# The output projection of attention as three fp32r products, its input split by ACT and POOL

## The diff under test

wo is split once, on VectorE, into a high part (rounded to fp32r) and a low part (the rest). For each tile ACT copies attnT into attnT_high as fp32r, and POOL subtracts that from attnT into attnT_low. b_project then waits for the low part and adds up three products: high by high, high by low, low by high. The new parts get places in the orders of ACT and POOL, and two projections of TensorE move behind a value tile (a_v).

```diff
@@ POOL
+                def attn_low(b, t):
+
+                    pool.wait_ge(attn_high_ready, b.at(T, t + 1))
+                    nc.gpsimd.tensor_tensor(attnT_low[t % 2][:], attnT[t % 2][:], attnT_high[t % 2][:],
+                                            ALU.subtract).then_inc(attn_low_ready, 1)
@@ POOL, run
                     if a:
                         square_low(a, 0)
                         square_low(a, 1)
+                    if b:
+                        attn_low(b, 0)
                     if n and not is_first(n) and not is_second(n):
                         add_bias(n)
+                    if b:
+                        attn_low(b, 1)
                     if a:
...
                         halve_q(a, 0)
                         halve_q(a, 1)
+                    if b:
+                        attn_low(b, 2)
                     if n:
                         norm_1(n)
...
                     if a:
                         scale_v(a)
+                    if b:
+                        attn_low(b, 3)
@@ ACT
+                def attn_high(b, t):
+
+                    act.wait_ge(attn_ready, b.at(T, t + 1))
+                    wait_for(act, wo_ready, b.at(T, t - 1))
+                    nc.scalar.activation(attnT_high[t % 2][:], attnT[t % 2][:], ACT.Copy) \
+                        .then_inc(attn_high_ready, 1)
@@ ACT, run
                     if a:
-                        for t in range(T):
-                            take_k(a, t)
+                        take_k(a, 0)
+                        take_k(a, 1)
+                    if b:
+                        attn_high(b, 0)
+                    if a:
+                        take_k(a, 2)
+                        take_k(a, 3)
...
                     if a:
                         norm_q(a, 0)
+                    if b:
+                        attn_high(b, 1)
+                    if a:
                         norm_q(a, 1)
                         take_v(a, 0)
                         take_v(a, 1)
                         take_v(a, 2)
                     if n and b:
                         rstd_1(n)
+                    if b:
+                        attn_high(b, 2)
+                    if n and b:
                         norm_1(n)
...
                     if c:
                         exp_logits(c)
+                    if b:
+                        attn_high(b, 3)
                     if n:
                         square_q(n, 0)
@@ DVE
                     dve.wait_ge(oT_ready, b.at(T, t + 1))
-                    wait_for(dve, wo_ready, b.at(T, t - 1))
+                    wait_for(dve, attn_low_ready, b.at(T, t - 1))
...
+                    nc.vector.tensor_copy(wo[0][:], wo_raw[:]).then_inc(wo_high_ready, 1)
+                    dve.wait_ge(wo_high_ready, 1)
+                    nc.vector.tensor_tensor(wo[1][:], wo_raw[:], wo[0][:], ALU.subtract).then_inc(wo_split, 1)
@@ PE
-                    pe.wait_ge(attn_ready, b.at(T, t + 1))
+                        pe.wait_ge(wo_split, 1)
+                    pe.wait_ge(attn_low_ready, b.at(T, t + 1))
                     for m in range(KH):
-                        mm = nc.tensor.matmul(tok, attnT[t % 2][:, m, :], wo[:, m, :],
-                                              start=(m == 0), stop=(m == KH - 1))
+                        for i, (x, w) in enumerate(((attnT_high, 0), (attnT_high, 1), (attnT_low, 0))):
+                            mm = nc.tensor.matmul(tok, x[t % 2][:, m, :], wo[w][:, m, :],
+                                                  start=(m == 0 and i == 0), stop=(m == KH - 1 and i == 2))
                     mm.then_inc(wo_ready, 1)
@@ PE, run
                         b_heads(b, 1)
                         b_scores(b, 2)
+                    if a:
+                        a_v(a, 0)
+                    if b:
                         b_project(b, 1)
                     if a:
-                        a_v(a, 0)
                         a_v(a, 1)
                         a_v(a, 2)
                     if b:
                         b_heads(b, 2)
                         b_scores(b, 3)
+                    if a:
+                        a_v(a, 3)
+                    if b:
                         b_project(b, 2)
-                    if a:
-                        a_v(a, 3)
```

More of the change, by code:

```diff
@@ L136, in build @@
         bbeta = sb("bbeta", [P, H])
-        wo = sb("wo", [P, KH, D])
+        wo_raw = sb("wo_raw", [P, KH, D])
+        wo = [sb(f"wo_{part}", [P, KH, D], F32R) for part in ("high", "low")]
         wff_raw = sb("wff_raw", [P, KH, FF])
@@ L189, in build @@
         attnT = [sb(f"attnT{i}", [P, KH, P]) for i in range(2)]
+        attnT_high = [sb(f"attnT_high{i}", [P, KH, P], F32R) for i in range(2)]
+        attnT_low = [sb(f"attnT_low{i}", [P, KH, P], F32R) for i in range(2)]
         h2 = [sb(f"h2_{i}", [P, T, D]) for i in range(2)]
@@ L241, in build @@
         qsq_low_ready = sem("qsq_low_ready")
+        attn_low_ready = sem("attn_low_ready")
         x_low_ready = sem("x_low_ready")
@@ L262, in build @@
         qsq_high_ready = sem("qsq_high_ready")
+        attn_high_ready = sem("attn_high_ready")
         qln_done = sem("qln_done")
@@ L297, in build @@
         wff_split = sem("wff_split")
+        wo_high_ready = sem("wo_high_ready")
+        wo_split = sem("wo_split")
         gating = sem("gating")
@@ L315, in build @@
         loads = [(bbeta[:], bb.partition_broadcast(P)), (causal[:], causal_in), (quadmask[:], quadmask_in),
-                 (wo[:], w_o.rearrange("(k p) m -> p k m", p=P)),
+                 (wo_raw[:], w_o.rearrange("(k p) m -> p k m", p=P)),
                  (wff_raw[:], w_ff.rearrange("(k p) m -> p k m", p=P)), (wb[:], w_b),
@@ L1124, in run @@
                         b_scores(b, 3)
-                        b_project(b, 2)
                     if a:
                         a_v(a, 3)
+                    if b:
+                        b_project(b, 2)
                     if n:
```

## What the kernel has to compute

```python
h = take(table, tokens) + bias                       # 16 sequences, 512 tokens, D = 256
x = layernorm(h)
q, k, v = heads(x @ Wq), heads(x @ Wk), heads(x @ Wv)   # 16 heads of 16
q, k = l2norm(q), l2norm(k); beta = sigmoid(x @ Wb + bb)
scores = einsum("blhd,bthd->bhlt", q, k) * beta * tril(ones)
out = einsum("bhlt,bthe->blhe", scores, v)
h = h + out.reshape(B, L, D) @ Wo                    # the product that is changed
h = h + ffn(layernorm(h))                            # base + shared + top-2 routed
```

## Where the time went without the edit

| | before |
|---|---|
| median of 3 runs | 624.98 us (622.02 to 625.6) |
| profiled execution: its own time, span | 622.39 us, 620.3 us |
| PE busy | 565.8 us (91%) |
| DVE busy | 491.5 us (79%) |
| ACT busy | 314.2 us (51%) |
| POOL busy | 256.9 us (41%) |
| ACT square of 128x256 f32 (L484), mean of one | 388 ns |
| mean granted TensorE clock | 0.978 |

### Profiler output for the unedited kernel

How to read it: one execution, slowest core, us unless ns; L and a number is a source line. 1 busy time by engine, 2 the same in 40 slices (tenths; PEclk the granted TensorE clock), 3 DMA queues, 4 the chain that set the end, 5 groups by cost and what they waited for, 6 DMA issues and landing times.

```text
span 620.3 us, 16485 instructions
## 1 busy us (share of the span) xinstructions
PE 565.8 (91%) x5888; PEld 456.3 (74%) x5888; DVE 491.5 (79%) x1214; ACT 314.2 (51%) x753; POOL 256.9 (41%) x340
## 2 busy tenths in 40 slices
PE   0878999999999999999999999999999999996865
PEld 0566778787877878787877878787877878774644
DVE  3347799797979889797979899897979798877643
ACT  1564564656565554646565654646564655622020
POOL 6737363717163453617163453627063452310000
PEclk9989999999999999999999999999999999998977
DMA  5101010202020010202020110102020100101010
GB/s 149 48 1 36 5 32 1 70 2 69 2 69 0 27 40 3 65 0 68 0 68 0 34 34 8 59 0 68 0 68 0 36 32 0 36 1 35 2 35 34
DMA packets 14510, 19.16 MB, mean 31 GB/s; under 512 B 2338, under 2 KB 12435, under 8 KB 14483
## 3 DMA queue, kind: packets, MB, share of 16 engines
q1 hardware_dynamic: 11410, 10.40, 5.0%
q0 software_dynamic: 3072, 8.39, 4.7%
HBM read 10.39 MB, written 8.39 MB: 30 GB/s over the span
## 4 chain that ended last, share of the span: by engine, by line
PE 80%; DVE 12%; issue 3%; ACT 2%; POOL 2%; DMA 0%; DVEq 0%; POOLq 0%
PE front L943 12%; PE score L989 11%; PE score L1079 10%; PE attn L1032 10%; PE attn L1045 9%; PE front L956 8%; DVE probs L645 7%; PE score L1086 5%; PE attn L1026 5%; PE front L928 2%; PE attn L1003 2%; PE front L976 1%; PE cps L1065 1%; POOL rows L367 1%; PE front L966 1%
## 5 line engine op out<-in xcount | busy, mean ns | idle before, releaser
L645 DVE TENSOR_TENSOR probs<-score,causal 128x512 f32<-128x512 f32 x256 | 159.0, 684 | 31.3 <-PE score L989 29.5
L422 POOL TENSOR_TENSOR vz<-vraw,vscale 128x256 f32<-128x256 f32 x64 | 44.9, 730 | 108.8 <-DVE vscale L772 108.8
L989 PE MATMUL score<-qeo,kT 32*128 32x256 f32 x1024 | 74.3, 404 | 0.0
L367 POOL DMA_INDIRECT rows<-table_in,idx x64 | 62.3, 973 | 27.8 <-issue 14.6
L1032 PE MATMUL attn<-probs,vz 128*32 128x128 f32 x2048 | 69.2, 275 | 5.0 <-DVE state L663 4.6
L1045 PE MATMUL attn<-wo,attnT 128*128 128x256 f32 x256 | 70.2, 397 | 2.3 <-DVE attnT L656 2.3
L402 POOL TENSOR_SCALAR xn<-rows,rstd,nmr 128x256 f32<-128x256 f32 x32 | 17.4, 549 | 129.7 <-DVE nmr L796 129.4
L1032 PEld LDWEIGHTS attn<-probs,vz 128*32 128x32 f32 x2048 | 52.5, 109 | 16.6 <-issue 16.6
L1045 PEld LDWEIGHTS attn<-wo,attnT 128*128 128x128 f32 x256 | 44.9, 191 | 19.3 <-issue 12.0
L989 PEld LDWEIGHTS score<-qeo,kT 32*128 32x128 f32 x1024 | 46.7, 186 | 12.1 <-issue 9.5
L392 POOL TENSOR_TENSOR qsq_low<-rq,qsq_high 128x512 fp32r<-128x512 f32 x32 | 40.4, 1283 | 29.5 <-ACT qsq_high L498 29.5
(11 more groups left out here) (109 smaller groups left out, 1294.4 us busy)
## 6 DMA issues: line engine op xcount, KB each, us to landing
result<-h SPq DMA_DIRECT2D x15, 512.0 KB, 2.9
rows<-table_in,idx POOLq DMA_INDIRECT x64, 2.8
result<-h SPq DMA_DIRECT2D x4, 128.0 KB, 1.7
wff_raw<-w_ff_in SPq DMA_DIRECT2D x1, 374.0 KB
vraw<-w_vb_in SPq DMA_DIRECT2D x1, 272.0 KB, 4.1
ksq<-w_q_in SPq DMA_DIRECT2D x1, 256.0 KB, 3.6
ksq<-w_k_in SPq DMA_DIRECT2D x1, 256.0 KB, 3.8
wo<-w_o_in SPq DMA_DIRECT2D x1, 256.0 KB
```

What stands on the lines that cost most here:

```text
L367: nc.gpsimd.indirect_dma_start(out=rows[n.parity][:, t, :], out_offset=None, in_=table, in_offset=bass.IndirectOffsetOnAxis(ap=idx[n.parit ...
L422: nc.gpsimd.tensor_tensor(v_heads(vz[a.parity], t, 0, PAIRS), v3, s3, ALU.mult) \
L645: nc.vector.tensor_tensor(probs[t % 2][:, g].rearrange("p m e l -> p (m e) l"), score[:, g].rearrange("p m e l -> p (m e) l"), causal[:].u ...
L989: mm = nc.tensor.matmul(score[:, g, m].rearrange("p e l -> p (e l)"), kT[b.parity][rows_, m, t * P:t * P + P], qeo[b.parity][rows_, m, t]. ...
```

## Measured

Run time went up by 4.8%.

| | before | after |
|---|---|---|
| median | 624.72 us (4 runs, 622.02 to 625.6) | 662.06 us (4 runs, 651.52 to 671.17) |
| ratio, 95% interval | | 1.048 (1.039 to 1.057) |
| profiled execution: its own time, span | 622.39 us, 620.3 us | 656.74 us, 654.9 us |
| q8, the instruction queue: packets | 18 | 36 |

The change makes the kernel slower. The times of after scatter over 20 us, those of before over 4, and over 8 in the 19 runs beside the experiments.

A forecast was written before the change was run, and what follows sets the result against it. It took TensorE, 91% busy in the steady steps, as the bound: 625 - 8 (products) + 12 (first projection) + 10 (last projection) + 1 (splitting wo) = 640 us, lowered to 637 for stalls filling existing waits; range 622 to 648.

The forecast's parts named there:

- The products are cheaper, 0.5 us a step: TensorE's projections: six fp32r matmuls take 0.75 to 0.8 us, not 0.86; 0.12 us saved each, 8 us over 64.
- The first projection stalls 0.7 us in each step: First projection of a step: low part comes about 329.2, TensorE is free at 328.4 to 328.5; 16 times, 12 us.
- The last projection stalls 0.6 us behind POOL's scale_v: Last projection of a step: POOL makes the low part after scale_v, 0.64 us more; 16 times, 10 us.
- The two middle projections find their low part ready: Middle projections of a step: scores and a value tile ahead, about 2 us, cover the longer way; no stall.
- A sum of 0.9 us a step: Whole step: the products' saving against the first and last projections' stalls; over the kernel - 8 + 12 + 10 us.
- the forecast's way to 617 us: Steady steps: VectorE's masks and residuals set the length, both stalls are absorbed, shorter matmuls count fully; faster by over 1%: 0.15.
- the forecast's 24 and 41 us: Added work on ACT and POOL, both half idle; costs only where it lies in the first and last projections' chains.
- The same sum holds for all 16 sequences: All steps: each stall counted 16 times and the saving over 64 projections, with no separate term for first or last steps.
- The rest of the program runs as before: Outside the projections: no term except the splitting of wo, about 1 us once.

## Review

### Why the prediction was right on the direction and wrong on the size

The forecast was 637 us, range 622 to 648, slower by the longer way through ACT and POOL. The median was 662.06. The main cause of the loss is that longer way, 21 us: with the code of the loop shifted by 48 semaphore increments, and nothing else touched, the changed kernel took 645.14 us against 623.96, and with the longer way alone, TensorE still multiplying in plain fp32, the kernel took 647.12 us against 623.75. The 17 us from 645.14 up to 662.06 went away with that shift of the code. In the one profiled execution of the changed kernel (656.74 us) they are stops of TensorE while its program is fetched again. The forecast had no term for them, and they are what put the time outside the range.

- **The products are cheaper, 0.5 us a step.** Right. With the products alone, and attnT written straight as fp32r, a step took 34.2 to 34.5 us instead of 34.8, and a projection 0.70 us instead of 0.86 and 1.05. Over 16 steps that is the credited 8 us. It comes out smaller inside the change: with the longer way kept, going from plain fp32 to the fp32r products took the kernel from 647.12 to 645.14 us only.
- **The first projection stalls 0.7 us in each step.** Right in kind, about twice too large: TensorE stood idle for 0.28 to 0.40 us in the loop. attnT to matmul took 1.4 us, where the forecast had 1.2, but VectorE finished attnT 0.99 us before the end of the transposes that hide it, not 0.56 as in the kernel before, as it had no older work in front of it in the step read.
- **The last projection stalls 0.6 us behind POOL's scale_v.** Right that it stalls, wrong on what holds it: in the loop it stood 0.26 to 0.31 us in about half of the steps and 0.37 to 0.87 in the others, and in both kinds POOL had ended scale_v 0.3 to 1.0 us before the high part came. VectorE had also finished its factor for scale_v earlier than before. What is waited for is the way from attnT alone.
- **The two middle projections find their low part ready.** Half right. The second did (0.76 us from the end of the matmul before it to its own end, against 1.05 before). The third stood 0.14 to 0.20 us, and took 1.15 in all.
- **A sum of 0.9 us a step.** Nearly right: the changed kernel without its stops took 14.7 us more over the 13 steps after the first full one, 1.1 a step. The sizes that were wrong offset each other. The stalls were not absorbed, which was the forecast's way to 617 us: with the longer way alone a step took 36.1 to 36.6 us. With the products alone the four projections of a step were 1.0 us shorter together and the step only 0.5; where the other half goes is not shown. The added work itself came out a little above the forecast's 24 and 41 us, 26.7 us on ACT and 46.9 on POOL, and the splitting of wo took VectorE 0.73 and 1.00 us once, against 1 us forecast.
- **The same sum holds for all 16 sequences.** This step failed, by some 6 us. It was read from one step in the middle. In the first sequence of attention the first projection stood 1.98 us and the last 3.08 us for POOL (2.38 and 3.08 us with the code unshifted, where POOL came to them out of its gathers and two subtracts, and out of scale_v); from there to the next sequence took 35.7 us instead of 30.3. In the last two sequences the last projections stood 2.62 and 1.80 us (0.93 and 0.55 before, for attnT), and the other three of the last sequence 0.7 us each (none before); the steps at the end have less work for TensorE to hide behind.
- **The rest of the program runs as before.** This is the step that failed most. The forecast put this at nothing without a reason. In the profiled execution two steps took 42.1 and 41.5 us instead of 35.9, 12 us, in gaps of TensorE with no releaser; the loop's branch took 3.80 and 3.46 us there instead of 0.08 to 0.24, and the instruction queue moved 36 packets instead of 18. Shifting the code by 110 or by 48 increments took the stops away. Shifting the code of the unchanged kernel by 33 brought them: 634.62 us instead of 623.96, 36 packets, steps of 41.4 and 41.3 us. So they are not a wait for the new semaphores, and they do not need the longer loop either; the place of the code is enough.

How far the stops go in the two runs of 667 and 671 us is not shown, as only one execution was profiled; that the scatter is 2.4 us without them and 20 us with them suggests that their number differs from run to run, and so does the lower mean granted clock of those two (0.956 and 0.946, against 0.965 in the profiled one). Why they come in some turns of the loop and not in others is open.

Which places are bad is an estimate, and an open one. The Trainium skill (Runtime: NRT & Kernel Launch, section Instruction fetch mechanics) says that TensorE's instruction memory holds 2048 instructions, is refilled in blocks of 256, and that a taken branch whose target is not held stalls. The traces agree on the size of a block, as 18 packets moved 0.29 MB, 16 KB each, and on the stall. By my count of the built programs (each plain fp32 product as two weight loads and two matmuls, as in the trace) the loop of the changed kernel lies from 1,689 to 3,311 and that of the kernel before from 1,657 to 3,247, plus what the runtime puts ahead; the traces record the same lengths of a turn, 1,622 and 1,590 instructions. Eight blocks would be touched, by that page all that fit, if the start lies before 1,792 and the end behind 3,328. If 72 to 81 instructions stand ahead, this holds for exactly the two programs that stopped and for none of the other six. That number was fitted and not measured, and the traces speak against it: at every stop 20 matmuls and 20 weight loads of the new turn ran before the second gap, where this count has the first block of the loop end 22 to 31 instructions behind its start. So the fit is not a rule to build on, and why a loop that just fits should be fetched again is open too.

The same section also says that only a window of two blocks serves a branch. The trace of before disagrees: between 180 and 520 us, while its loop of 1,590 instructions, 6.2 blocks, turned, no packet of the instruction queue came.

### What to carry to other kernels

Splitting an operand for cheaper products puts two more engines in series between its maker and its user; count that way (here 1.4 us) against what TensorE has to do meanwhile at every place of the step, and again in the first and last steps, where it has less. When a small change moves the time by far more than its waits explain, and the runs scatter, look for waits on "issue" at the loop's turn, at the length of the loop's branch and at the packets of the instruction queue before looking at the data, and shift the code by some tens of idle instructions (48 here) to see whether the loss follows it.

### What the runs showed of the hardware

- A loop of TensorE can lose 5.6 to 6.6 us in a turn, depending on where its code lies: 33 semaphore increments ahead of it made an unchanged kernel slower (634.62 us against 623.96; ratio 1.010, 1.006 to 1.014), and 64 of them did nothing (624.47 us against 623.75). At such a turn the branch took 3.5 to 4.8 us instead of 0.08 to 0.24.
- Such a stop costs twice, in the gaps and in the clock behind them. After a stretch with 2.91 busy us of 8, TensorE's granted clock was 0.57 for 4 us, and the scores of one tile took 2.09 us at 1.2 GHz instead of 1.15. The Trainium skill (TensorE: Matmul & The Clock Gate, section The HAM clock gate) names these two levels, 1.2 and 2.4 GHz, for an idle and a busy TensorE; the trace agrees.
- 110 semaphore increments ahead of TensorE's first matmul moved it from 16.1 to 22.1 us; 64 of them did not move it (15.85 us, 15.94 before), as it waits for the first xn until then.
- Three fp32r products of 256 columns for each half took less than one plain fp32 product: 0.70 us against 0.86 to 1.05 for a whole projection, from the end of the matmul before it to its own end.
- POOL's subtract on 256 columns took 0.73 us, more than half of its 1.28 us on 512.
